# Low parts of the first token tiles: VectorE's subtraction, or a second transpose less the high part on TensorE

**Profile.** One profiled execution on the slowest core, in us unless ns is written; L12 is line 12 of the kernel. 1 busy time (PEld: TensorE's weight loads), 2 busy tenths in 40 slices (PEclk: granted clock), 3 DMA queues, 4 the chain that ended last, 5 costly groups with the idle time before them and its releaser, 6 DMA issues.

```text
span 354.8 us, 5274 instructions; the slowest of 8 cores (353.7 to 354.8 us)
## 1 busy us (share of the span) xinstructions
PE 345.0 (97%) x1980; PEld 299.8 (85%) x1980; DVE 261.9 (74%) x562; ACT 159.0 (45%) x334; POOL 92.7 (26%) x80
## 2 busy tenths in 40 slices
PE   7899999999999999999999999999999999999993
PEld 6888889889888898889888898898888978978872
DVE  6865495989762677866879678767797578778983
ACT  2485572447262352663442636443626345333320
POOL 4362840244221042412240412242401201211001
PEclk9999999999999999999999999999999999999998
DMA  6997285221962021222130011330110300920001
GB/s 189 317 259 220 92 264 151 59 75 46 262 194 78 2 78 32 69 63 87 60 91 0 30 61 59 91 89 1 36 54 2 89 0 15 262 84 0 0 2 59
DMA packets 9097, 32.13 MB, mean 91 GB/s; under 512 B 1136, under 2 KB 1264, under 8 KB 8304
## 3 DMA queue, kind: packets, MB, share of 16 engines
q1 hardware_dynamic: 9072, 31.79, 30.6%
HBM read 31.26 MB, written 0.52 MB: 90 GB/s over the span
## 4 chain that ended last, share of the span: by engine, by line
PE 91%; DVE 3%; DMA 2%; ACT 1%; issue 1%; SPq 0%; POOLq 0%; POOL 0%; DVEq 0%
PE score L1115 12%; PE accum L1115 12%; PE score L1191 9%; PE accum L1141 9%; PE accum L1127 6%; PE tp L1257 4%; PE tp L1209 4%; PE score L1397 4%; PE accum L1300 3%; PE tp L1300 3%; DMA raw_v<-wv 2%; PE tp L1259 2%; PE accum L1230 2%; PE accum L1425 2%; PE accum L1169 2%; PE score L1230 2%
## 5 line engine op out<-in xcount | busy, mean ns | idle before, releaser
L608 POOL TENSOR_TENSOR w_kqo<-raw_kqo,w_kqo 128x512 fp32r<-128x512 f32 x16 | 20.8, 1297 | 143.7 <-ACT w_kqo L685 143.7
L745 ACT ACTIVATE probs<-score,small 128x512 f32<-128x512 f32 x48 | 32.8, 687 | 55.5 <-DVE small L944 39.4
L1115 PE MATMUL score<-tokens,w_kqo 128*128 128x512 f32 x192 | 47.5, 396 | 0.0
L1115 PE MATMUL accum<-tokens,w_kqo 128*128 128x512 f32 x192 | 46.3, 390 | 0.0
L1115 PEld LDWEIGHTS accum<-tokens,w_kqo 128*128 128x128 f32 x192 | 36.0, 188 | 7.6
L1115 PEld LDWEIGHTS score<-tokens,w_kqo 128*128 128x128 f32 x192 | 35.1, 188 | 6.9
L598 POOL TENSOR_TENSOR w_kqo<-raw_kqo,w_kqo 128x1024 fp32r<-128x1024 f32 x14 | 33.6, 2398 | 13.4 <-ACT w_kqo L681 13.4
L1191 PE MATMUL score<-keys,qt 128*128 128x512 f32 x144 | 36.5, 396 | 0.3 <-DVE qt L838 0.2
L1141 PE MATMUL accum<-w_v,tokens 128*128 128x512 f32 x144 | 33.5, 391 | 0.0
L1191 PEld LDWEIGHTS score<-keys,qt 128*128 128x128 f32 x144 | 26.2, 188 | 6.7 <-DVE qt L838 0.7
L1141 PEld LDWEIGHTS accum<-w_v,tokens 128*128 128x128 f32 x144 | 26.8, 188 | 5.5
(11 more groups left out here) (165 smaller groups left out, 750.3 us busy)
## 6 DMA issues: line engine op xcount, KB each, us to landing
raw_kqo<-wkqo SPq DMA_DIRECT2D x14, 512.0 KB, 4.3
ternary_f<-w SPq DMA_DIRECT2D x2, 2816.0 KB, 13.7
raw_kqo<-wkqo SPq DMA_DIRECT2D x18, 256.0 KB, 2.9
raw_v<-wv SPq DMA_DIRECT2D x7, 512.0 KB, 4.2
ternary_f<-x SPq DMA_DIRECT2D x8, 256.0 KB, 7.9
ternary_f<-w SPq DMA_DIRECT2D x1, 1536.0 KB, 11.7
tokens_f<-w SPq DMA_DIRECT2D x1, 1536.0 KB, 9.7
ternary_f<-w SPq DMA_DIRECT2D x1, 1280.0 KB, 8.9
```

The lines of the kernel that those rows point to most:

```text
L608: nc.gpsimd.tensor_tensor(w_kqo[:, n % 2, 1, 2 * D:3 * D], raw_kqo[:, 2 * D:3 * D], f32(w_kqo[:, n % 2, 0, 2 * D:3 * D]), ALU.subtract).th ...
L745: nc.scalar.activation(probs[:, PLACES[n]:PLACES[n] + HALF], score[n][:, :], ACT.Exp, bias=negmax[:, t:t + 1], scale=1.0 if n == 1 else -1 ...
L1115: ins = nc.tensor.matmul(bank(op)[:, :], w_kqo[:, head % 2, a, c * E:(c + 1) * E], xnt[:, b, c, half_of(half)], start=(c == 0 and n == 0), ...
```

**Timings so far.**

| what | value |
|---|---|
| median of 3 runs | 356.83 us (356.73 to 381.53) |
| the profiled execution: its time, its span | 356.66 us, 354.8 us |
| spans of the cores in the profile | 353.7 to 354.8 us |
| granted TensorE clock, the two dies | 0.996 and 0.995 of 2.4 GHz |
| busy: TensorE, VectorE, ScalarE, GpSimd | 97%, 74%, 45%, 26% |
| TensorE's share of the chain that ended last | 91% |

**Reference program.**

```python
def block(x):                                    # 16 heads of 128, model width 512
    n = layernorm(x)
    q, k, v = n @ W_Q.T, n @ W_K.T, n @ W_V.T    # for each head
    p = softmax(causal(q @ k.T / sqrt(128)))
    x = x + layernorm(sum_over_heads((p @ v) @ W_O.T))
    n = layernorm(x)
    g = silu(n @ w1q.T) * (n @ w3q.T)            # ternary weights, hidden 1365
    return x + layernorm(g @ w2q.T)
```

**Modification.** For tiles 0 to 3 the low part is made on TensorE and ScalarE. TensorE transposes the tile twice, into two banks. ScalarE copies the first bank as the high part. A matmul with the negated identity as its stationary operand (`minus`, made once by ScalarE in a buffer that is free then) adds the negated high part to the second bank, and ScalarE copies that bank as the low part. Tiles 4 to 7 keep VectorE's subtraction. The order changes too: on VectorE the statistics of tiles 2 and 3 stand in a row, tile 7 is normalized there (before by ScalarE), and the low parts of tiles 4 to 7 precede that of the first values; on TensorE tile 3 is transposed ahead of the first value projections, and tiles 6 and 7 behind the first chunk of the keys. Three of 17 dummy calls go, and the banks are dealt out anew.

```diff
--- before.py
+++ after.py
@@ -44,9 +44,9 @@
 HUGE = 3.0e38
 EPS = 1e-5
 TERMS = ((0, 0), (0, 1), (1, 0))
-XBANKS = 5
-
-AWAIT = 10, 2, 1, 4
+
+AWAIT = 10, 1, 1, 2
+SUMS_OF = 4
 LAST = HEADS - 1
 
 
@@ -60,7 +60,7 @@
 EARLY = (("V", 0, 0), ("V", 0, 1), ("K", 0, 0), ("Q", 0, 0), ("K", 0, 1))
 
 
-VECTOR_NORMS, SCALAR_NORMS = (0, 1, 2, 3, 6), (4, 5, 7)
+VECTOR_NORMS, SCALAR_NORMS = (0, 1, 2, 3, 6, 7), (4, 5)
 
 VARIANCES = ((0, 1), (1, 1), (2, 1), (3, 1), (4, 2), (6, 2))
 
@@ -268,6 +268,7 @@
         qt = rounded("qt", 2, ROWS)
         y_rows = rounded("y_rows", C, 2, 2, P)
         zt = rounded("zt", 2, 2, ROWS)
+        minus = y_rows[:, 0, 0, 0, :]
 
         def sbuf(name, *shape):
             whole = (slice(None),) * (1 + len(shape))
@@ -302,7 +303,8 @@
         score = [ctx.enter_context(nc.psum_tensor(f"score{i}", [P, HALF], F32)) for i in range(3)]
         tp = [ctx.enter_context(nc.psum_tensor(f"tp{i}", [P, HALF], F32)) for i in range(2)]
         accum = [ctx.enter_context(nc.psum_tensor(f"accum{i}", [P, HALF], F32)) for i in range(3)]
-        xbank = tp + score
+        xbank = tp + tp + tp + score[0:2]
+        lobank = score + accum[2:3]
         tbank = tp + score[:1]
 
 
@@ -315,6 +317,7 @@
         s_rows_hi, s_rows = sem("s_rows_hi"), sem("s_rows")
         s_y, s_y_hi, s_y_free = sem("s_y"), sem("s_y_hi"), sem("s_y_free")
         s_xt, s_xhi, s_xlo = sem("s_xt"), sem("s_xhi"), sem("s_xlo")
+        s_minus, s_xless = sem("s_minus"), sem("s_xless")
         s_kq_in, s_kq_hi, s_kq, s_k0 = sem("s_kq_in"), sem("s_kq_hi"), sem("s_kq"), sem("s_k0")
         s_kq1_in = sem("s_kq1_in")
         s_kq0_in, s_kq0_hi = [sem(f"s_kq0_in{n}") for n in range(2)], sem("s_kq0_hi")
@@ -673,8 +676,14 @@
 
             def x_hi(n):
                 act.wait_ge(s_xt, n + 1)
-                nc.scalar.activation(x_cols(0, n), xbank[n % XBANKS][:, :].rearrange("p (c q) -> p c q", c=C), ACT.Copy
+                nc.scalar.activation(x_cols(0, n), xbank[n][:, :].rearrange("p (c q) -> p c q", c=C), ACT.Copy
                                      ).then_inc(s_xhi, 1)
+
+            def x_less(n):
+
+                act.wait_ge(s_xless, n + 1)
+                nc.scalar.activation(x_cols(1, n), lobank[n][:, :].rearrange("p (c q) -> p c q", c=C), ACT.Copy
+                                     ).then_inc(s_xlo, 1)
 
             def kq_hi(n):
                 act.wait_ge(s_kq1_in if n == 1 else s_kq_in, 16 * max(n - 1, 1))
@@ -711,20 +720,24 @@
                 nc.scalar.activation(w_kqo[:, 0, 0, half_of(half)], raw_kqo[:, half_of(half)], ACT.Copy
                                      ).then_inc(s_kq0_hi, 1)
 
+            act.wait_ge(s_const, 2)
+            nc.scalar.activation(minus, identity[:, :], ACT.Copy, scale=-1.0).then_inc(s_minus, 1)
             x_hi(0)
             x_hi(1)
-            x_hi(2)
+            x_less(0)
+            x_less(1)
             first_v_hi(0)
             first_v_hi(1)
+            x_hi(2)
             x_hi(3)
+            x_less(2)
+            x_less(3)
             first_kq_hi(0)
+            result_hi(("V", 0, 0))
+            first_kq_hi(1)
             x_norm(4)
             x_norm(5)
-            result_hi(("V", 0, 0))
-            x_norm(7)
-            x_hi(4)
-            first_kq_hi(1)
-            for n in range(5, KT):
+            for n in range(4, KT):
                 x_hi(n)
             kq_hi(1)
             result_hi(("V", 0, 1))
@@ -828,7 +841,7 @@
 
             def x_lo(n):
                 dve.wait_ge(s_xhi, n + 1)
-                nc.vector.tensor_tensor(x_cols(1, n), xbank[n % XBANKS][:, :].rearrange("p (c q) -> p c q", c=C),
+                nc.vector.tensor_tensor(x_cols(1, n), xbank[n][:, :].rearrange("p (c q) -> p c q", c=C),
                                         f32(x_cols(0, n)), ALU.subtract).then_inc(s_xlo, 1)
 
             def result_lo(op):
@@ -910,24 +923,21 @@
             x_statistics(0, 1)
             x_statistics(1, 1)
             early_norm(0)
+            early_norm(1)
             x_statistics(2, 1)
-            early_norm(1)
-            x_lo(0)
+            x_statistics(3, 1)
             early_norm(2)
-            x_statistics(3, 1)
-            x_lo(1)
-            x_lo(2)
             early_norm(3)
             first_v_lo(0)
             first_v_lo(1)
             x_statistics(4, 2)
-            x_lo(3)
             x_statistics(6, 2)
+            first_k_lo()
             early_norm(6)
+            early_norm(7)
+            for n in range(SUMS_OF, KT):
+                x_lo(n)
             result_lo(("V", 0, 0))
-            first_k_lo()
-            for n in range(4, KT):
-                x_lo(n)
             result_lo(("V", 0, 1))
             result_lo(("K", 0, 0))
             result_lo(("Q", 0, 0))
@@ -1091,13 +1101,25 @@
                     pe.wait_ge(s_xn0, VECTOR_NORMS.index(n) + 1)
                 else:
                     pe.wait_ge(s_xn, SCALAR_NORMS.index(n) + 1)
-                if n >= XBANKS:
-
-                    pe.wait_ge(s_xlo, n - XBANKS + 1)
+                if n >= 6:
+                    pe.wait_ge(s_xlo, n - 5)
+                elif n >= 2:
+                    pe.wait_ge(s_xhi, n - 1)
                 for c in range(C):
-                    ins = nc.tensor.transpose(xbank[n % XBANKS][:, c * P:(c + 1) * P], xin[:, n, c * P:(c + 1) * P],
-                                              identity[:, :])
+                    place, tile = xbank[n][:, c * P:(c + 1) * P], xin[:, n, c * P:(c + 1) * P]
+                    ins = nc.tensor.transpose(place, tile, identity[:, :])
                 ins.then_inc(s_xt, 1)
+                if n < SUMS_OF:
+                    for c in range(C):
+                        nc.tensor.matmul(lobank[n][:, c * P:(c + 1) * P], xin[:, n, c * P:(c + 1) * P], identity[:, :],
+                                         start=(c == 0), stop=False, is_transpose=True)
+
+            def x_minus_hi(n):
+
+                pe.wait_ge(s_minus, 1)
+                pe.wait_ge(s_xhi, n + 1)
+                nc.tensor.matmul(lobank[n].rearrange("p (c q) -> p c q", c=C), minus, x_cols(0, n), start=False, stop=True
+                                 ).then_inc(s_xless, 1)
 
             def take_turn(op):
 
@@ -1106,16 +1128,17 @@
 
                     pe.wait_ge(s_acc_free, done(RING[at - 2]))
 
-            def keys(op):
+            def keys(op, chunks=range(C)):
                 head, half = op[1], op[2]
-                if op in RING:
+                if op in RING and 0 in chunks:
                     take_turn(op)
-                for c in range(C):
+                for c in chunks:
                     for n, (a, b) in enumerate(TERMS):
                         ins = nc.tensor.matmul(bank(op)[:, :], w_kqo[:, head % 2, a, c * E:(c + 1) * E],
                                                xnt[:, b, c, half_of(half)], start=(c == 0 and n == 0),
                                                stop=(c == C - 1 and n == 2))
-                ins.then_inc(s_acc, 1)
+                if C - 1 in chunks:
+                    ins.then_inc(s_acc, 1)
 
             def queries(op):
                 head = op[1]
@@ -1312,19 +1335,31 @@
                     ins.then_inc(s_x1t, 1)
 
 
-            for n in range(3):
-                keep_busy(AWAIT[n])
-                x_transpose(n)
+            keep_busy(AWAIT[0])
+            x_transpose(0)
+            keep_busy(AWAIT[1])
+            x_transpose(1)
+            x_minus_hi(0)
+            keep_busy(AWAIT[2])
+            x_minus_hi(1)
+            x_transpose(2)
             keep_busy(AWAIT[3])
+            x_transpose(3)
             first_values(0, range(2))
-            x_transpose(3)
+            x_minus_hi(2)
+            x_minus_hi(3)
             first_values(0, range(2, 3))
-            for tile in range(1, HK):
-                first_values(tile)
-            for n in range(4, KT):
+            first_values(1)
+            first_values(2)
+            first_values(3)
+            for n in range(4, 6):
                 x_transpose(n)
             pe.wait_ge(s_k0, 1)
-            keys(("K", 0, 0))
+            pe.wait_ge(s_xlo, HK)
+            keys(("K", 0, 0), range(0, 1))
+            x_transpose(6)
+            x_transpose(7)
+            keys(("K", 0, 0), range(1, C))
             pe.wait_ge(s_kq, 1)
             pe.wait_ge(s_xlo, KT)
             queries(("Q", 0, 0))
```

**Predicted.** After its first 11 us the kernel was taken as bound by TensorE, busy 97% of the span. Terms of +1.4 and +0.5 us gave +1.9, perhaps +2.1 with the queries' delay: 358.7 us predicted, range 356.8 to 361.0.

**After the run.** New time over old: 1.0021, so close to no change.

The changed kernel takes 357.79 us (median of 18 runs) where the kernel before takes 356.82 us beside it: a ratio of 1.0021, interval 1.0011 to 1.0031, so 0.75 us (0.4 to 1.1). One run of each kernel took far longer (404.81 us, with a granted clock of 0.81 to 0.83 on one die, and 381.53 us); such runs are left out of the ratios and spans here, so that 0.75 us is less than the 0.97 us between the two medians. It is slower, by 0.75 us where 1.9 us were forecast.

The account below looks back on a forecast made before the run.

Parts of the forecast that it names:

- 1.9 us were forecast: Whole kernel: sum of the added TensorE time, +1.9 us, perhaps +2.1; slower by over 2% had chance 0.02, within 2% 0.97.
- when tile 3's statistics start: VectorE: they wait for tile 3's load until 9.80 us, so tile 2 is normalized at about 10.6 to 11.2 us.
- +1.4 us: TensorE after tile 3's transposes and eight value matmuls: it stands at 14.4 us where it stood at 13.0.
- The new order: VectorE and TensorE: tile 3's statistics precede tile 2's normalization, and both transposes of tile 3 precede the value projections; part of +1.4 us.
- The added TensorE work: TensorE: subtracting matmuls of tiles 2 and 3 add 0.23 us each, +0.5 us; those of tiles 0 and 1 fall into the wait.
- VectorE's freed time: VectorE: four subtractions of 0.68 us taken away stood beside a full TensorE, so removing them gives back nothing.
- The forecast wait before the queries: VectorE reduces the first values only behind tile 7, which may hold the queries up by 0.1 to 0.3 us.
- The clock: TensorE idle some 2.5 us before 11.2 us: granted clock may drop from 2.4 to 1.2 GHz, giving 361 to 362 us.

**Why the prediction was right in its sign and wrong in its size.**

**The main cause of the outcome.** The kernel became 0.75 us slower mainly because tile 2 reaches TensorE later, 9.94 us instead of 9.37 us on the mean of the eight cores, and little of that is taken back behind this point: tile 4 is transposed 0.48 us later, the queries start 0.45 us later, the first scores 0.45 us later and the cores end 0.4 us later. TensorE is nearly full from there on: up to the first scores it waits only 0.20 us, before the queries. Ahead of that point tile 2's statistics begin 0.68 us later; they now stand behind tile 1's normalization on VectorE. With that swap alone undone they began at 6.60 us, where they began before (6.62), and tile 2 was normalized at 9.00 us, but it came to TensorE at 9.86 us, since the second transposes and subtractions of tiles 0 and 1 then stood in its way. So the order of VectorE and the added TensorE work hold tile 2 in turn, and undoing one leaves the other.

The rest, some 0.35 us, shows only in the slowest core: over all runs it ends 0.84 us above the mean of the cores in the changed kernel, and 0.43 and 0.64 us above it in the kernel before in two other sets of runs. In the profiled execution this core is the one in which tile 3's load came last (its statistics waited 0.79 us for it), and the chain that ended last runs from that load to tile 2's transposes. When tile 3's statistics were put behind tile 2's normalization again, they waited for their load in no core, and the distance shrank from 0.84 to 0.43 us. Both fit a dependence on the arrival of tile 3's load. How much of the 0.35 us it makes is not shown; the run that was to test it, with that load issued earlier on another queue, delayed the first load instead.

**The step that failed: when tile 3's statistics start.** The prediction took 9.80 us, where they waited for their load, from the trace of the slowest core, and put tile 2's normalization behind them at 10.6 us and the transposes after it. From this came +1.4 us up to the end of the first eight value matmuls. In the changed kernel these statistics start at 8.38 us on the mean (7.90 to 8.95) and tile 2 is normalized at 9.34 us, 1.3 us earlier than forecast. The first eight value matmuls and tile 3's transposes are done at 13.14 us, where they were done at 12.98 before: +0.16 us in place of +1.4. When tile 4 is transposed the forecast of +1.9 us stands against a measured +0.48, and this step is 1.2 of the 1.4 us between them. That the time itself missed by less, 0.75 against 1.9 us, is the slowest core's addition, which no step of the prediction had, and so luck. The 9.80 us was true of one core; in the other seven cores of the same execution the statistics did not wait for the load. That core was also the only one where the value projections had waited for their weights 0.72 us and not 0.40, so that its stretch from tile 2 to tile 4 (9.29 us) was longer than that of the others (8.43 us) and made a poor base.

**The new order was charged as a loss, and it hides work.** The prediction held that tile 3's statistics in front of tile 2's normalization cost time. They run while GpSimd computes tile 2's power. From the start of tile 2's statistics to its normalization it takes 1.90 us without them and 2.04 us with them, on the mean of the cores: nothing in the five cores where tile 3's load does not have to be waited for, and 0.19, 0.26 and 0.63 us in the three that wait for it. So the mechanism was there, in three cores and at less than the forecast size. With the two swapped back, tile 2 came only 0.15 us earlier, TensorE waited 0.82 us before tile 3, tile 4 was transposed 0.88 us later, and the cores ended 0.71 us later on the mean. With the old order of tiles 0 to 3 and the new low parts the cores ended 1.08 us after the kernel before; with the new order and VectorE's low parts, 1.22 us after it; with both new, 0.4 us (0.6 us against the lower of the two sets of the kernel before). The ratios of the times give 1.0, 1.5 and 0.75 us, with intervals that overlap, so that the ranking rests on the mean spans and the stages.

**The added TensorE work: right in price, wrong in where it counts.** The subtracting matmuls took 0.23 us each and four transposes 0.44 us, as summed. That TensorE is dense is right too: two dummy calls put back lengthened the stretch from tile 2 to tile 4 from 8.44 to 8.90 us. But of 1.27 us added in that stretch in core 0 nothing is left, since fewer dummies and a vanished wait for the value weights save 1.01 us and the value matmuls 0.31 us.

**VectorE's freed time.** The prediction said that it gives back nothing. Against the kernel before this holds: tile 4 to the queries takes 4.87 us after and 4.90 before. But it is what lets the new order work: with the subtractions back on VectorE in the new order the same stretch takes 6.10 us, with a wait of 0.83 us for tile 6's normalization. The forecast wait before the queries is there, 0.20 us, but does not lengthen that stretch.

**The clock.** The risk that TensorE's idle time ahead of tile 2 would slow it did not come up: that wait is 0 to 0.96 us, not 2.5 us, the four transposes behind it take 0.60 to 0.66 us in every core, and the granted clock over the span is 0.995 to 0.999. It did come up where one load was moved to another queue and TensorE stood idle for 1.78 to 3.50 us ahead of tile 0: there the stretch from tile 0's transposes to tile 2's took 0.97 us longer.

**What to carry to other kernels.**

A wait for a load in the profile of the slowest core is one draw: before it goes into a sum, read the same row in the other cores, and take as the base the stretch that most of them share. Statistics whose result goes to another engine and back leave a gap; work put into that gap costs little even if it stands ahead of what is urgent (0.14 us here for 0.7 us of statistics), but where its own load is late it holds the urgent work too. A change that moves work between engines and reorders them at once can hide in each half a loss that only the other half takes away, so price the halves together.

**What the runs showed of the hardware.**

One load moved from SyncE's queue to ScalarE's, so that it is issued at 0.72 us beside the first one, made tile 0's statistics start at 5.65 us instead of 3.80 on the mean of the cores, and the kernel took 360.8 us. The second queue did not move more data: 194 GB/s in the first 10 us instead of 196, mean of the cores. The Trainium skill says the same under "DMA: Bandwidth & Descriptors", section "Issuing engines are not separate DMA queues": the transfers of all engines end on the same 16 DMA engines and interleave. The trace agrees.

In the slowest core of the same kernel TensorE stood idle for 3.5 us up to 9.69 us, and the next four transposes took 1.12 us, the four behind them 1.06 us; at 15.19 us four take 0.60 us. In another core, idle for 3.42 us, the same transposes took 1.11 and 1.06 us, and there the granted clock reads 0.50 from 10 to 12 us: the lower of its two levels, 1.2 and not 2.4 GHz. It falls to 0.50 behind the idle time in five of the eight cores. In the slowest core and two others that column stays at 1.00 over the same doubled durations, so a granted clock of 1.00 in a short stretch is to be checked against the durations. The Trainium skill, "TensorE: Matmul & The Clock Gate", Part 1, says that "the default state is throttled, and activity releases the throttle", and these durations fit it.
